# Ternary weights written by ScalarE's sign from a transposed host layout, and all of q transposed by TensorE

### Which function is being tuned?

```python
def bit_linear(x, w, b):
    gamma_x = clip(max(abs(x), axis=-1), 1e-5)
    scale_x = 127.0 / gamma_x
    x_dq = clip(round(x * scale_x), -128, 127) / scale_x
    gamma_w = clip(mean(abs(w)), 1e-5)
    w_dq = clip(round(w / gamma_w), -1, 1) * gamma_w
    return einsum('bsd,hd->bsh', x_dq, w_dq) + b

x = x + tanh(g_xattn) * attention(layernorm(x), ctx, ctx)   # softmax(q k / sqrt(8)) v
h = silu(bit_linear(n, gate_w, gate_b)) * bit_linear(n, val_w, val_b)   # n = layernorm(x)
x = x + tanh(g_ffn) * bit_linear(h, out_w, out_b)
```

### What was edited?

The host lays the weights out transposed and cut for 128 partitions, and the two bias vectors likewise, so that the DMA brings them into SBUF as the products need them. GpSimd still rounds by adding the constant; ScalarE's sign, with minus the constant as bias, then writes -1, 0 and 1 in bf16 directly into `gvT` and `outT`, in six passes. The conversion to `w_int`, the six transposing turns of TensorE and VectorE's clamps are left out. q of batches 3 to 7 goes the way of batches 1 and 2, and the transposing DMA is left out.

```diff
-    Q_AT, Q_BY_PE = (PAIRS - 1, 1), 3
+    Q_AT = (PAIRS - 1, 1)
-    WHOLE_AT = {2: (0,), 4: (1,), 6: (2,)}
+    SIGN_AT = {(4, 1): (0, 0), (5, 1): (0, 1), (6, 1): (1, 0), (6, 2): (1, 1), (7, 1): (2, 0), (7, 2): (2, 1)}
-        w_int = [sb(f"w{i}_int", [P, HID * E // P], BF16) for i in range(3)]
-        gvT = sb("gvT", [P, 2, KC, NB, P], BF16)
+        gvT = sb("gvT", [P, 2, KC, HID], BF16)
-        w_at = {(3, 6): 0, (4, 6): 1, (5, 6): 2, (6, 6): 3, (7, 6): 4, (8, 4): 5}
+        w_at = {}
...
-                if p == Q_AT[k > 0] and k + 1 < Q_BY_PE:
+                if p == Q_AT[k > 0] and k + 1 < B:
                     fills.append(("q", k + 1, 0))
...
             def load_w(i):
 
-                if i < 2:
-                    sp.dma_start(w_sb[i][:], (gate_w, val_w)[i].rearrange("(p r) d -> p (r d)", p=P)).then_inc(w_in[i], 16)
-                else:
-                    sp.dma_start(w_sb[2][:].rearrange("p (c h) -> p c h", c=KC),
-                                 out_w.rearrange("(c p) h -> p c h", p=P)).then_inc(w_in[2], 16)
+                sp.dma_start(w_sb[i][:], (gate_w, val_w, out_w)[i]).then_inc(w_in[i], 16)
...
-                b = k + 2
-                if Q_BY_PE <= b < B:
-                    sp.wait_ge(q_split, 5 * b)
-                    sp.dma_start(q_stack[:, b, :].rearrange("p (h s) -> p h s", s=S), q_nat[:, b % 2].rearrange("s h c d -> s (h c d)"),
-                                 transpose=True).then_inc(q_in[b % 2], 16)
...
-            def whole_weights(i, half):
-
-                cols = slice(half * RH, (half + 1) * RH)
-                pool.wait_ge(w_rounded, 2 * i + half + 1)
-                nc.gpsimd.tensor_scalar(w_int[i][:, cols], w_sb[i][:, cols], 1.0, -MAGIC,
-                                        ALU.mult, ALU.add).then_inc(w_whole, 1)
...
+            def sign_weights(i, half):
+
+                cols = slice(half * RH, (half + 1) * RH)
+                act.wait_ge(w_rounded, 2 * i + half + 1)
+                dst = outT[:, half * HB:(half + 1) * HB, :].rearrange("p r e -> p (r e)") if i == 2 else gvT[:, i, half, :]
+                nc.scalar.activation(dst, w_sb[i][:, cols], ACT.Sign, bias=minus_magic[:]).then_inc(w_signed, 1)
...
-                    if p == Q_AT[k > 0] and k + 1 < Q_BY_PE:
+                    if p == Q_AT[k > 0] and k + 1 < B:
                         queries(k + 1)
...
+                    if (k, p) in SIGN_AT:
+                        sign_weights(*SIGN_AT[k, p])
...
-            def move_weights(n):
...
-                nc.vector.tensor_scalar(dst, src, 1.0, -1.0, ALU.min, ALU.max).then_inc(w_done, 1)
...
-                elif kind == "w":
-                    which = n // WU
-                    pe.wait_ge(w_whole, 2 * (which + 1))
...
             def scores_a(b, p):
                 pe.wait_ge(k_ready, b // 2 + 1)
-                if b < Q_BY_PE:
-                    pe.wait_ge((q_low, q_high)[p // 2], b + 1)
-                else:
-                    pe.wait_ge(q_in[b % 2], in_count(b))
+                pe.wait_ge((q_low, q_high)[p // 2], b + 1)
...
                 if n == 0:
                     pe.wait_ge(a_free, PAIRS * B)
-                    pe.wait_ge(w_done, 2 * WU)
+                    pe.wait_ge(w_signed, 4)
...
+def laid_out(name, a):
+
+    if name.endswith("_w"):
+        return a.T.reshape(-1, P, a.shape[0]).transpose(1, 0, 2).reshape(P, -1)
+    if name.endswith(("gate_b", "val_b")):
+        return a.reshape(-1, P).T
+    return a
```

More of the change, by code:

```diff
@@ L29, in build @@
     D = E // HEADS
-    HID = gate_w.shape[0]
+    HID = P * gate_b.shape[1]
     assert S == P and ctx_kv.shape[2] == KV * D
@@ L84, in build @@
         neg_half = sb("neg_half", [P, 1])
+        minus_magic = sb("minus_magic", [P, 1])
         x_sb = sb("x_sb", [P, B, E])
@@ L167, in build @@
         ln1_step, ln1_pool = sem("ln1_step"), sem("ln1_pool")
-        q_in = [sem("q_in0"), sem("q_in1")]
         q_first, q_split, q_tr, q_low, q_high = sem("q_first"), sem("q_split"), sem("q_tr"), sem("q_low"), sem("q_high")
@@ L180, in build @@
         w_summed, wgam_step, so_done = sem("w_summed"), sem("wgam_step"), sem("so_done")
-        w_rounded, w_whole, w_done, v_ones = sem("w_rounded"), sem("w_whole"), sem("w_done"), sem("v_ones")
+        w_rounded, w_signed, v_ones = sem("w_rounded"), sem("w_signed"), sem("v_ones")
         b_split, b_rows = sem("b_split"), sem("b_rows")
@@ L242, in y_bank @@
             return 1 if t == B - 1 else 6 if t < 4 or t % 2 else 7
-        def in_count(b):
-            return 16 * len(range(b, Q_BY_PE - 1, -2))
         def scores_at(k, u):
@@ L279, in _ @@
             for i, v in enumerate((gate_b, val_b)):
-                sp.dma_start(bias_sb[:, i, :], v.rearrange("(p r) -> p r", p=P)).then_inc(bias_in, 16)
+                sp.dma_start(bias_sb[:, i, :], v).then_inc(bias_in, 16)
             for k in range(SLOTS):
@@ L317, in _ @@
             nc.gpsimd.memset(neg_half[:], -0.5).then_inc(const_step, 1)
+            nc.gpsimd.memset(minus_magic[:], -MAGIC).then_inc(const_step, 1)
             nc.gpsimd.memset(ones[:], 1.0).then_inc(const_step, 1)
-            pool.wait_ge(const_step, 4)
+            pool.wait_ge(const_step, 5)
             for m in (ident, ident_b):
@@ L351, in split_q @@
                     pool.wait_ge(q_split, done + 1)
-                    if b >= Q_BY_PE + 2:
-                        pool.wait_ge(q_in[b % 2], in_count(b - 2))
-                    elif b >= 2:
+                    if b >= 2:
                         pool.wait_ge(q_tr, 2 * (b - 1))
@@ L529, in _ @@
                         round_weights(i, half)
-                for i in WHOLE_AT.get(k, ()):
-                    for half in range(2):
-                        whole_weights(i, half)
                 if k == 4:
@@ L847, in high_max @@
                 nc.vector.tensor_reduce(max_high[:, b % 2], neg_max[:, b % 2].unsqueeze(2), AX.X, ALU.max).then_inc(max_step, 1)
-            def move_weights(n):
[L851 to L855, removed]
-                else:
-                    dst = gvT[:, which, :, r:r + WR, :].rearrange("p c r h -> p c (r h)")
-                    src = misc_b.rearrange("p (c n) -> p c n", c=KC)
-                nc.vector.tensor_scalar(dst, src, 1.0, -1.0, ALU.min, ALU.max).then_inc(w_done, 1)
             def weight_scale(n):
@@ L1012, in _ @@
                     denominators(k - 3)
-                if 1 <= k and k + 1 < Q_BY_PE:
+                if 1 <= k and k + 1 < B:
                     queries(k + 1)
@@ L1032, in _ @@
                         stats1_of(2 * pair + 1, 1)
-                if k < B - 1 and turns[k][6] and turns[k][6][0] == "w":
-                    move_weights(turns[k][6][1])
                 row_max(k, 3)
-                if k == B - 1:
-                    move_weights(turns[k][6][1])
                 weights_step(k, 3)
@@ L1061, in _ @@
             stats2_of(5, 1)
-            move_weights(WUNITS - 1)
             outputs_in(6)
@@ L1125, in misc_idle @@
                     pe.wait_ge(misc_free, free_after(n))
-                    if order[n - 1][0] == "w":
-                        pe.wait_ge(w_done, order[n - 1][1] + 1)
             def turn_of(turn):
@@ L1274, in up @@
                 for c in range(KC):
-                    nc.tensor.matmul(ps[:, bank, :], xqT[:, t, c, :], gvT[:, which, c, half * HB:(half + 1) * HB, :],
+                    nc.tensor.matmul(ps[:, bank, :], xqT[:, t, c, :], gvT[:, which, c, half * HALF:(half + 1) * HALF],
                                      start=(c == 0), stop=False)
@@ L1298, in down @@
                     pe.wait_ge(o_done, B)
-                    pe.wait_ge(w_done, WUNITS)
+                    pe.wait_ge(w_signed, 6)
                 elif t == 4:
@@ L1362, in _ @@
             values(B - 2, 0)
-            turn_of(("w", WUNITS - 1))
             scores_b(B - 1, 0)
@@ L1415 @@
     for name in _INS:
-        a = _np.ascontiguousarray(inputs[name])
+        a = _np.ascontiguousarray(laid_out(name, _np.asarray(inputs[name])))
         arrays[f"in_{name}"] = a
```

### Where does the old version spend its time?

The page is one execution under the profiler, slowest core; times in us unless marked ns, Lnnn a source line. Parts: engine busy times, 40 slices in busy tenths (PEclk is TensorE's granted clock), DMA queues, the critical chain, the costliest instruction groups (busy, mean ns, idle before and its releaser), DMA issues.

```text
span 129.1 us, 3095 instructions
## 1 busy us (share of the span) xinstructions
PE 110.9 (86%) x1021; PEld 63.3 (49%) x1025; DVE 102.8 (80%) x247; ACT 86.9 (67%) x176; POOL 100.8 (78%) x173
## 2 busy tenths in 40 slices
PE   3987998994989989899889889679999998997881
PEld 3976886761454444545235433222345544454770
DVE  5988997748657859989499976797999896979951
ACT  4046538998679667775776686695699868966310
POOL 7418899889998998999869988888495899599500
PEclk9999999999999999999999999999999999999999
DMA  4879910009804809301700000000000001110112
GB/s 81 176 301 423 387 61 5 0 5 170 162 0 85 92 5 87 81 5 33 140 0 1 8 4 10 0 3 0 3 3 5 0 0 41 41 41 24 61 42 84
DMA packets 15641, 8.61 MB, mean 67 GB/s; under 512 B 12938, under 2 KB 15114, under 8 KB 15370
## 3 DMA queue, kind: packets, MB, share of 16 engines
q1 hardware_dynamic: 14442, 8.03, 25.9%
q10 hardware_dynamic: 1184, 0.39, 1.2%
HBM read 4.60 MB, written 1.05 MB: 44 GB/s over the span
## 4 chain that ended last, share of the span: by engine, by line
PE 29%; POOL 27%; DVE 20%; issue 10%; ACT 8%; DMA 1%; SPq 1%; POOLq 0%; ACTq 0%; DVEq 0%
PE ps L1275 7%; DVE neg_max L837 6%; PE ps L1315 5%; PE ps L1254 4%; POOL q_nat L356 3%; PE ps L1321 3%; PE ps L1281 3%; POOL xn L349 2%; POOL q_nat L367 2%; ACT hqT L750 2%; POOL q_res L360 2%; ACT probs L604 2%; PE ps L1292 2%; POOL q_nat L363 2%; PE ps L1237 2%
## 5 line engine op out<-in xcount | busy, mean ns | idle before, releaser
L837 DVE TENSOR_REDUCE neg_max<-ps 128x8 f32<-128x1024 f32 x32 | 38.8, 1219 | 9.4 <-PE ps L1225 9.3
L604 ACT ACTIVATE probs<-ps 128x512 f32<-128x512 f32 x64 | 35.5, 601 | 7.4 <-PE ps L1237 6.9
L1321 PE MATMUL ps<-ones 128*128 128x128 f32 x128 | 20.2, 303 | 2.1 <-POOL ident_b L321 2.1
L1237 PE MATMUL ps<-q_stack,k_stack 50*128 50x512 bf16 x64 | 18.2, 385 | 4.3 <-DMA q_stack<-max_T 2.4
L1321 PEld LDWEIGHTS ps<-ones 128*128 128x128 f32 x128 | 17.5, 210 | 3.1 <-POOL ident_b L321 2.1
L1254 PE MATMUL ps<-probs,v_tiles 128*32 128x512 f32 x128 | 17.0, 603 | 0.9 <-ACT k_stack L617 0.6
L1275 PE MATMUL ps<-gvT,xqT 128*128 128x512 bf16 x60 | 16.5, 380 | 0.8 <-ACT gate L611 0.6
L1225 PEld LDWEIGHTS ps<-k_stack,q_stack 48*128 48x128 bf16 x256 | 8.8, 94 | 12.8 <-issue 11.9
L1225 PE MATMUL ps<-k_stack,q_stack 48*128 48x128 bf16 x256 | 13.7, 217 | 1.5 <-ACT q_stack L623 0.8
L750 ACT ACTIVATE hqT<-ps 128x512 bf16<-128x512 bf16 x15 | 8.2, 594 | 7.3 <-PE ps L1292 7.3
L926 DVE TENSOR_TENSOR w_sb<-gate,ps 128x512 f32<-128x512 f32 x16 | 10.8, 677 | 2.8 <-ACT gate L611 2.7
(11 more groups left out here) (133 smaller groups left out, 231.9 us busy)
## 6 DMA issues: line engine op xcount, KB each, us to landing
w_sb<-in_L_ffn_gate_w SPq DMA_DIRECT2D x1, 1024.0 KB, 9.3
w_sb<-in_L_ffn_val_w SPq DMA_DIRECT2D x1, 1024.0 KB, 12.3
w_sb<-in_L_ffn_out_w SPq DMA_DIRECT2D x1, 1024.0 KB, 11.6
out<-y SPq DMA_DIRECT2D x7, 128.0 KB, 1.7
x_sb<-in_x SPq DMA_DIRECT2D x1, 512.0 KB, 10.3
ctx_sb<-in_ctx ACTq DMA_DIRECT2D x1, 256.0 KB, 3.8
x_sb<-in_x SPq DMA_DIRECT2D x2, 128.0 KB, 3.2
x_sb<-in_x SPq DMA_DIRECT2D x1, 256.0 KB, 3.9
```

The source lines that it names most:

```text
L604: nc.scalar.activation(probs[:, n % PRING, :], ps[:, 4 + n % 2, :], ACT.Exp, scale=SCALE).then_inc(exp_done, 1)
L837: nc.vector.tensor_reduce(neg_max[:, b % 2, :].rearrange("s (e pg) -> s e pg", e=2)[:, :, p * G:(p + 1) * G], ps[:, at:at + 2, :].rearrang ...
L1237: nc.tensor.matmul(ps[:, 4 + n % 2, :], k_stack[row:row + ROWS, b, p, :], q_stack[row:row + ROWS, b, p * G * S:(p + 1) * G * S], start=Tru ...
L1321: nc.tensor.matmul(ps[:, bank, 0:P], ones[:], ones[:], start=True, stop=True)
```

### How long did it take before?

| what | value |
|---|---|
| time, median of 2 runs | 131.58 us (131.03 to 132.13) |
| the profiled execution's own time | 130.92 us |
| its span in the profile | 129.1 us |
| TensorE matmul busy | 110.9 us (86%) |
| VectorE busy | 102.8 us (80%) |
| GpSimd busy | 100.8 us (78%) |
| ScalarE busy | 86.9 us (67%) |
| granted TensorE clock, mean | 0.998 |

### Faster or slower?

Run time went up by 1.2%.

The changed kernel took 133.59 us (median of 11 runs, 133.45 to 139.0); the kernel before, run beside it, 133.05 us (median of 10, 131.03 to 136.05). The ratio is 1.0122, 95% interval 1.0079 to 1.0165: about 1% slower, inside the 2% band. At 0.998 or above the kernel before took 131.04 to 131.19 us in the runs beside the experiments, but for one of 131.27 us, and the changed kernel 133.45 to 133.75 in ten of thirteen, the others up to 134.66. At full clock the loss is thus about 2.4 us, 1.8%.

What follows compares the result with a forecast made beforehand. ScalarE was to bind the attention stage: 46.2 + 11.5 = 57.7 us, at 93% busy 62.0 us, 1.0 us more, hidden layers unchanged. Forecast 132.5 us, 8 times in 10 between 128.0 and 136.5 us.

Steps and rivals of the forecast that it cites:

- no change beyond 2%: Whole kernel: 132.5 us, with chance 0.41 of within 2%, 0.28 of faster and 0.31 of slower by over 2%.
- the sum adds 1.0 us for ScalarE: Attention stage: with ScalarE 93% busy, 57.7 us of its work last 62.0 us, 1.0 us more than before.
- ScalarE becomes the binding engine: Attention stage: five q copies and six sign passes add 11.5 us, taking ScalarE from 46.2 to 57.7 us.
- 93% or 95%: ScalarE in the attention stage: its load is 95% of the present length; 93% is the busy share assumed throughout.
- three of the added copies in slots 5 to 7: ScalarE's load is heaviest in slots 5 to 7, with three q copies and five of six sign passes there.
- a balance, +1.4 us: TensorE, attention stage: five more q transpose sets add about 5.3 us, 48 weight transposes leave with 3.9 us.
- Six sign passes at 1.07 us each: ScalarE, attention stage: sign passes priced by its Abs pass of the same 128x1024 shape, 6.4 us in all.
- The ring of PSUM banks: Attention stage: a q fill takes one of the scores' two bank pairs, so TensorE's next scores await ScalarE's copy; unpriced.
- the waits for the maxima's DMA: TensorE waited 2.3 + 1.8 us for the row maxima's DMA on SyncE's queue; removing that queue wait pays for ScalarE's load.

### Why was the prediction right in its time and half wrong in its mechanism?

- The time. Forecast was 132.5 us (128.0 to 136.5) and no change beyond 2%; measured was 133.59 us, ratio 1.0122 (1.0079 to 1.0165). Both came out. That the middle lies so near is partly luck: the sum adds 1.0 us for ScalarE, where the kernels are 2.4 us apart at full clock (131.1 and 133.5 us) and the medians, with lower clocks among them, 0.5 us.
- The main cause of the outcome. Moving q of five batches from the DMA to TensorE puts two pieces of about 1 us side by side into a slot: TensorE's sixteen transposes, 1.00 us between the scores and the value products, and ScalarE's copy of the result, 1.04 us between the exponentials. TensorE's scores and ScalarE's exponentials wait for each other once a slot, so either piece lengthens it. Slots 4 to 6 grew from 24.20 to 27.19 us. With q by TensorE alone and the weights as before the kernel took 133.03 us at full clock, so nearly all of the loss is there.
- The two pieces, one at a time. With q left on the DMA and sixteen dummy transposes and a dummy VectorE cast put at those places the kernel took 133.7 us, without the dummies 130.9, and slots 4 to 6 were 0.93, 0.81 and 0.55 us longer: the transposes are enough. With five dummy copies on ScalarE and no transposes the clock fell and the time tells nothing, but in the one slot before the fall (slot 3, clock 1.00) the exponentials came 0.94 us late, against 0.89 us in the changed kernel: there the copy is enough too. Copies on top of the transposes cost little more: 0.4 us with dummies (133.7 to 134.1), and 0.6 us came back when VectorE made them in the changed kernel (132.8 to 133.0). What copies alone would cost in the other slots stays open.
- The prediction's step "ScalarE becomes the binding engine" was right in part. In four of the five slots with new q work the chain of waits runs through ScalarE's copy, and in slots 6 and 7 ScalarE was busy 91% and 97% of the time. But over the stage it was 87% (53.84 of 62.10 us), not 93% or 95%, and taking its copies away gave back 0.6 us of 2.4. An engine's sum of busy time was taken for the thing that binds, where the stage is a loop of dependent steps and the place of a step decides. (The prediction also counts three of the added copies in slots 5 to 7; there are two, in slots 5 and 6.)
- The step that missed: TensorE was priced as a balance, +1.4 us for five sets of transposes against six weight turns, on an engine with room. The work was about as forecast, 1.00 us a set, but it doesn't net, as the sets lengthened three slots by 2.29 us together. The weight turns (0.62 us each) stood where TensorE waits for the exponentials anyway, as far as the slots show (24.20 us with them, 24.46 with the sign passes in their place).
- Six sign passes at 1.07 us each were forecast; they took 1.19 us, 0.7 us more in all. The Trainium skill (ScalarE: Activation LUTs, What ACT_TABLE_LOAD costs) puts a per-partition pointer operand, which the bias of the sign is and the Abs pass has not, at about 93 ns; the traces are near it, 1.18 to 1.20 against 1.07 us. No table load came with the sign: the changed kernel has two in all, as the kernel before.
- The ring of PSUM banks. It was named as a price. With all the work as dummies outside the ring, slots 4 to 6 took 27.28 us, against 27.19 us in the changed kernel, so no price of it can be seen. VectorE's share is ruled out too: with VectorE making both copies in the changed kernel, 1.38 us of its time a slot, these slots took 26.75 us, as they did with one dummy cast of 0.74 us beside the dummy transposes.
- The gains. With the sign passes alone, q as before, the kernel took 130.92 us in its one execution at full clock, against 131.1: what the new path of the weights takes off GpSimd, TensorE and VectorE is about worth what its sign passes (7.1 us of ScalarE's work) cost. One part of the gain is visible. From the last output turn of the stage to the value products behind it TensorE needs 2.37 us instead of 3.23, with the sign passes alone and in the changed kernel alike. The prediction took the waits for the maxima's DMA as 2.3 + 1.8 us, but these are two records of the same waits: 1.8 us of TensorE's matmuls, of which 0.7 us stayed. The one of 1.39 us near 32 us went, and the output turn of slot 3 came 0.43 us sooner than before (35.78 against 36.21 us), a set of transposes more notwithstanding; with all the work as dummies and the transposing DMA left in it came at 36.18 us and the kernel took 134.1 us, not 133.5.
- What the prediction didn't see is the clock. With the sign passes alone and q on the transposing DMA, TensorE idled 1.45 us behind it near 32 us and the clock fell to 1.2 GHz for over 6 us; nine of its ten executions were below full clock, and 18 of 28 of the kernel before below 0.994, against three of sixteen of the changed one. Over all runs the medians are 133.05 and 133.59 us, 0.5 us apart, against 2.4 us at full clock, so part of the loss seems to come back as a steadier clock. Whether the missing DMA or the added transposes do it was not separated.

### What carries over to other kernels?

Before pricing work that moves to an engine, find the loop that sets the length of a slot, and ask whether the new work stands between two of its steps or in a wait beside it. The same 1 us of transposes lengthened three slots by 0.93, 0.81 and 0.55 us, though TensorE was busy only 86% of the time. Where the moved work leaves a piece on two engines at the same place, taking one away shows little, as the other holds the slot: 0.4 to 0.6 us here, where one copy alone had cost 0.94 us. Try each alone against the kernel without either, and read the chain of waits in every slot, not in one. A dummy of the work, with nothing depending on it, placed exactly there tells its place from its coupling.

### What did the runs show of the hardware?

- GpSimd's tensor_scalar with add and min took 3.64 us for 128x1024 f32 to bf16, with multiply and add 1.05 us: 3.5 times, at the same shape and types.
- A wait of 1.45 us on TensorE went with a fall of the granted clock from 2.4 to 1.2 GHz in one execution, one of 1.51 us in another; the kernel before had the same wait, 1.39 us long, at clock 1.00 during and after it. With five ScalarE copies added and no TensorE work the mean clock was 0.93 to 0.85 and the kernel took 143.4 us (median of 4, 140.6 to 146.9); with 80 transposes and five VectorE casts on top it was 0.987 to 1.0 and 135.4 us (median of 6, 134.1 to 135.9). More work made the kernel faster.
- Sixteen transposes of 128x128 bf16 back to back took 1.00 us, 63 ns each. The Trainium skill (TensorE: Matmul & The Clock Gate, Wait — 56ns, not 53.3ns?) gives 55.6 ns start to start for back-to-back matmuls of 128 columns at the full clock; the trace is somewhat above it, with a weight load for each.
- With the sign passes alone and q by DMA, a transposing DMA held SyncE's queue for 1.97 us, and the small DMA behind it was issued only then, at 30.04 us, though its data was there from 28.2 us on.
